# Edge pass of a graph layer: exponents read from PSUM, turns of 12 batches, two small operations moved to ScalarE

**Profile.** How to read it: one execution, slowest core, us unless ns; L and a number is a source line. 1 busy time by engine, 2 the same in 40 slices (tenths; PEclk the granted TensorE clock), 3 DMA queues, 4 the chain that set the end, 5 groups by cost and what they waited for, 6 DMA issues and landing times. The chain is left out here.

```text
span 2894.4 us, 57278 instructions
## 1 busy us (share of the span) xinstructions
PE 2050.4 (71%) x12411; PEld 1696.8 (59%) x12412; DVE 1861.5 (64%) x4137; ACT 1198.5 (41%) x3065; POOL 1314.7 (45%) x1309
## 2 busy tenths in 40 slices
PE   0294704777777777777777775443499999999995
PEld 0263502555555555555555554443499999999994
DVE  4678587988889988989988988641133333333331
ACT  0163542555555555545555554112233333333331
POOL 3021006777777777777777775017422222122221
PEclk9597957999999999999999998556699999999997
DMA  6236426766666666666666664327422222222223
GB/s 176 83 141 171 122 74 189 194 190 186 191 194 191 195 191 192 193 183 194 195 192 192 192 195 136 106 98 252 164 37 37 37 35 36 35 37 37 37 35 102
DMA packets 259038, 393.23 MB, mean 136 GB/s; under 512 B 44366, under 2 KB 207289, under 8 KB 258679
## 3 DMA queue, kind: packets, MB, share of 16 engines
q1 hardware_dynamic: 189659, 227.31, 26.5%
q0 software_dynamic: 62912, 158.45, 22.3%
q10 hardware_dynamic: 6348, 6.40, 0.7%
HBM read 315.93 MB, written 82.50 MB: 138 GB/s over the span
## 5 line engine op out<-in xcount | busy, mean ns | idle before, releaser
L731 POOL DMA_INDIRECT rows<-h_rows,row_idx x880 | 958.4, 1089 | 311.0 <-issue 264.9
L845 PE MATMUL ps_sum<-weighted,onehot_f 128*128 128x264 f32 x1760 | 495.9, 429 | 329.1 <-ACT onehot_f L770 252.4
L845 PEld LDWEIGHTS ps_sum<-weighted,onehot_f 128*128 128x128 f32 x1760 | 343.0, 205 | 417.8 <-DVE acc L937 251.7
L755 ACT ACTIVATE enc<-ps_enc 128x512 f32<-128x512 f32 x440 | 261.5, 594 | 643.7 <-PE ps_enc L820 625.4
L1762 POOL DMA_INDIRECT node_out<-e_out,node_row x105 | 163.1, 1553 | 628.7 <-ACT e_out L1837 619.0
L833 PE MATMUL ps_hd<-hd,onehot 128*128 128x264 bf16 x2640 | 382.0, 282 | 25.7 <-DVE prod L914 12.0
L1793 PE MATMUL e_ps_ht<-e_rows_t,w_now 128*128 128x128 f32 x3360 | 394.1, 276 | 0.0
L1793 PEld LDWEIGHTS e_ps_ht<-e_rows_t,w_now 128*128 128x128 f32 x3360 | 385.1, 193 | 0.3 <-ACT e_rows_t L1829 0.3
L1803 PE MATMUL e_ps_y<-w_t,hidden_t 128*128 x1680 | 379.9, 379 | 0.0
L1899 DVE TENSOR_SCALAR hidden_t<-e_ps_ht,b_cols 128x128 f32<-128x128 f32 x420 | 118.4, 344 | 401.1 <-PE e_ps_ht L1793 400.9
L1803 PEld LDWEIGHTS e_ps_y<-w_t,hidden_t 128*128 128x128 f32 x1680 | 311.0, 190 | 39.3
(11 more groups left out here) (350 smaller groups left out, 2441.8 us busy)
## 6 DMA issues: line engine op xcount, KB each, us to landing
hd<-hd_part_rows SPq DMA_DIRECT2D x440, 198.0 KB
loc_row<-local_rows SPq DMA_DIRECT2D x110, 256.0 KB
w_in<-in_W SPq DMA_DIRECT2D x16, 1024.0 KB
rows<-h_rows,row_idx POOLq DMA_INDIRECT x880
list_rows<-zero_rows SPq DMA_DIRECT2D x53, 260.0 KB, 7.5
e_rows<-list_rows SPq DMA_DIRECT2D x106, 130.0 KB
hd_part_rows<-h_parts SPq DMA_DIRECT2D x49, 198.0 KB, 2.0
h_rows<-h_row SPq DMA_DIRECT2D x49, 136.0 KB, 1.7
```

The source lines that it names most:

```text
L731: pool.indirect_dma_start(rows[s][:, v, :], None, k.h_rows[:, :], bass.IndirectOffsetOnAxis(ap=src_idx[s][:, v:v + 1], axis=0)).then_inc(r ...
L755: nc.scalar.activation(enc[:, p % 2].rearrange("p v (h d) -> p v h d", d=HW)[:, :, :, 0:D], ps_enc[:, :, :].rearrange("p v (h d) -> p v h ...
L845: last = nc.tensor.matmul(ps_sum[p % 2][:, 0:ROW], onehot_f[:, b, :], weighted[:, b, :], start=v == 0, stop=v == 1)
```

**Old kernel.**

- median of 3 runs: 2895.06 us (2886.08 to 2897.09)
- the profiled execution: 2896.13 us, span 2894.4 us
- busy share of the span: PE 71%, DVE 64%, ACT 41%, POOL 45%
- from 1130 to 1280 us (inside the edge pass): of 150 us: PE 111.87, DVE 132.41, ACT 74.59, POOL 110.33 busy; granted TensorE clock 0.93, DMA share 0.68
- from 1280 to 1430 us: of 150 us: PE 110.84, DVE 136.75, ACT 79.22, POOL 110.89 busy; granted clock 0.97
- first `weighted` of four steps in a row: starts at 1215.74, 1243.20, 1266.62 and 1291.08 us
- `fade_by_h` on DVE (L979): 220 ns each; the next operation starts 0.14 us after it

**Reference program.**

```python
def _L0_gnn_ref(x, W, a_src, a_dst, edge_W, edge_b, bias, edge_attr, edge_index):
    N, H, D = 6250, 8, 32
    h = (x @ W.T).reshape(n, H, D)
    src, dst = (edge_index[0], edge_index[1])      # 100,000 edges, sorted by dst
    h_src = h[src]
    h_dst = h[dst]
    alpha = jnp.einsum('ehd,hd->eh', h_src, a_src) + jnp.einsum('ehd,hd->eh', h_dst, a_dst)
    enc = jax.nn.relu(edge_attr @ edge_W.T + edge_b).reshape(-1, H, D)
    alpha = alpha + jnp.sum(enc * h_dst, axis=-1)
    alpha = jnp.where(alpha >= 0, alpha, 0.2 * alpha)
    amax = jax.ops.segment_max(alpha, dst, num_segments=n)
    ex = jnp.exp(alpha - amax[dst])
    denom = jax.ops.segment_sum(ex, dst, num_segments=n)
    attn = ex / jnp.maximum(denom[dst], 1e-10)
    out = jax.ops.segment_sum(h_src * attn[..., None], dst, num_segments=n)
    return out.reshape(n, H * D) + bias
...
x = x + graph_attention(xn, ...) + linear_attention(xn, ...)
x = x + experts(_layernorm(x), ...)
```

**Modification.** The exponents are no longer copied from PSUM into `ex`; VectorE weights with `ps_ex` directly. So everything that writes to that PSUM bank now waits for a quarter of the weighting, ScalarE's `rise` waits for the last one, and `ex_t` is turned behind it. ScalarE's copy `ex` is gone; ScalarE gets the copy of the row indices (from GpSimd) and `fade_by_h`, the rescaling factor spread over the heads (from VectorE), which stands directly behind `fade`. On VectorE the first addition to `alpha` moves ahead of the rescaling of `acc`; the subtraction of one in the rescaling is replaced by a table `not_first`. The gather of a batch may start when the first quarter of the old rows has been weighted, where it waited for the fourth. The loop body has 12 batches: 4 turns, and the last four batches are written out.

```diff
-TURNS = (NBATCH - 4) // 3
+LONG = 12
+TURNS = (NBATCH - 4) // LONG
+TAIL = 3 + LONG * TURNS
...
             def gather(n, s):
-                pool.wait_ge(weighted_ready, n * 4 + 4)
-                pool.sem_inc(pool_seen, 1)
-                nc.gpsimd.tensor_copy(src_idx[s][:, :], k.src_col[:, bass.ds(n * VB, VB)]).then_inc(idx_ready, 1)
+                pool.wait_ge(weighted_ready, n * 4 + 1)
                 pool.wait_ge(idx_ready, n + 1)
...
+            def sources(n, s):
+                act.wait_ge(weighted_ready, n * 4 + 1)
+                nc.scalar.copy(src_idx[s][:, :], k.src_col[:, bass.ds(n * VB, VB)]).then_inc(idx_ready, 1)
...
                 nc.scalar.activation(ex_t[:, :], shifted[:, :], ACT.Exp).then_inc(exp_ready, 1)
+                act.wait_ge(weighted_ready, m * 4 + 12)
                 nc.scalar.activation(rise[:, :], ps_ends[:, 1:2], ACT.Relu, scale=-1.0, bias=best[:, 0:1]).then_inc(rise_ready, 1)
                 act.wait_ge(rise_ready, m + 1)
                 nc.scalar.activation(fade[:, :], rise[:, :], ACT.Exp, scale=-1.0).then_inc(fade_ready, 1)
-
-            def turned_back(m, s):
-                act.wait_ge(ex_turned, m + 2)
-                act.wait_ge(weighted_ready, m * 4 + 4)
-                nc.scalar.copy(ex[:, s].rearrange("p v h -> p (v h)"), ps_ex[:, :]).then_inc(ex_ready, 1)
+                act.wait_ge(fade_ready, m + 1)
+                act.wait_ge(fade_met, m + 1)
+                nc.scalar.activation(fade_by_h[:, :], k.ident[:, 0:H], ACT.Copy, scale=fade[:, 0:1]).then_inc(fade_spread, 1)
...
                         if met and q == 3 and pair == 0:
                             exponents(n - 1)
+                        if ahead and q == 0 and pair == 1:
+                            sources(n + 1, (j + 1) % 3)
...
             with act.Fori(0, TURNS) as it:
-                for j in range(3):
-                    batch(it * 3 + (3 + j), j, True, True, True)
+                for j in range(LONG):
+                    batch(it * LONG + (3 + j), j % 3, True, True, True, True)
...
             def turn_logits(m, s):
...
+                pe.wait_ge(weighted_ready, m * 4 + 10)
...
             def meet_ends(m):
                 pe.wait_ge(ends_ready, m + 1)
+                pe.wait_ge(weighted_ready, m * 4 + 11)
...
             def meet_fades(m):
                 pe.wait_ge(sel_ready, m + 1)
+                pe.wait_ge(fade_spread, m + 1)
                 pe.wait_ge(faded, m + 1)
-                pe.wait_ge(ex_ready, m + 2)
+                pe.wait_ge(weighted_ready, m * 4 + 13)
...
             def weigh(m, q, s):
                 if q == 0:
-                    dve.wait_ge(ex_ready, m + 2)
+                    dve.wait_ge(ex_turned, m + 2)
...
-                                        ex[:, s, 4 * q:4 * q + 4, :].unsqueeze(3).to_broadcast([P, 4, H, HW]), ALU.mult).then_inc(weighted_ready, 1)
+                                        ps_ex[:, 4 * q * H:(4 * q + 4) * H].rearrange("p (v h) -> p v h", h=H).unsqueeze(3).to_broadcast([P, 4, H, HW]), ALU.mult).then_inc(weighted_ready, 1)
...
-                nc.vector.scalar_tensor_tensor(sums, ps_fade[:, :].unsqueeze(2).to_broadcast([P, H, HW]), 1.0, sums, ALU.add, ALU.mult).then_inc(faded, 1)
+                nc.vector.scalar_tensor_tensor(sums, ps_fade[:, :].unsqueeze(2).to_broadcast([P, H, HW]), k.not_first[:, bass.ds(m, 1)], sums,
+                                               ALU.add, ALU.mult).then_inc(faded, 1)
...
             def first_rows(m):
-                nc.vector.tensor_scalar(row_sel[:, :], k.iota_row[:, :], k.first_at[:, bass.ds(m, 1)], None, ALU.is_equal)
-                dve.wait_ge(fade_ready, m + 1)
-                nc.vector.scalar_tensor_tensor(fade_by_h[:, :], k.ident[:, 0:H], fade[:, 0:1], k.ident[:, 0:H], ALU.mult, ALU.subtract).then_inc(sel_ready, 1)
+                dve.wait_ge(fade_met, m + 1)
+                nc.vector.tensor_scalar(row_sel[:, :], k.iota_row[:, :], k.first_at[:, bass.ds(m, 1)], None, ALU.is_equal).then_inc(sel_ready, 1)
...
+                    if met and q == 0:
+                        add_sources(n - 1, s1, turn if j > 0 else turn - 1)
                     if q == 0 and old:
                         fade_first(n - 2, tiles[0])
                         first = tiles
                     if met and q == 0:
-                        logits(n - 1, s1, turn if j > 0 else turn - 1)
+                        leak(n - 1, s1)
```

More of the change, by code:

```diff
@@ L65 @@
 R = 8
-TURNS = (NBATCH - 4) // 3
-assert NT % G == 0 and NT % R == 1 and E < EROWS * EW and VB * H == P and NBATCH == 3 * TURNS + 4
+LONG = 12
+TURNS = (NBATCH - 4) // LONG
+TAIL = 3 + LONG * TURNS
+assert NT % G == 0 and NT % R == 1 and E < EROWS * EW and VB * H == P and LONG % 3 == 0 and NBATCH > TAIL
 class Ctx:
@@ L643, in edge_pass @@
         alpha = sb("alpha", [P, 3, VB, H])
-        ex = sb("ex", [P, 3, VB, H])
         weighted = sb("weighted", [P, 8, ROW])
@@ L674, in edge_pass @@
             sem("logits_step"), sem("logits_ready"), sem("logits_turned"), sem("best_step"), sem("ends_ready"), sem("ends_met"))
-        shifted_ready, rise_ready, exp_ready, fade_ready, ex_turned, ex_ready = (
-            sem("shifted_ready"), sem("rise_ready"), sem("p_exp_ready"), sem("fade_ready"), sem("ex_turned"), sem("ex_ready"))
-        sel_ready, fade_met, faded = sem("sel_ready"), sem("fade_met"), sem("faded")
+        shifted_ready, rise_ready, exp_ready, fade_ready, ex_turned = (
+            sem("shifted_ready"), sem("rise_ready"), sem("p_exp_ready"), sem("fade_ready"), sem("ex_turned"))
+        sel_ready, fade_spread, fade_met, faded = sem("sel_ready"), sem("fade_spread"), sem("fade_met"), sem("faded")
         weighted_ready, away_ready, onehot_f_ready, summed, added = (
@@ L709, in _ @@
             bring_edges(0, 0)
[L710 to L713, removed]
+            with sp.Fori(0, TURNS) as it:
+                for j in range(LONG):
+                    batch(it * LONG + j, j % 3, False)
+            for n in range(LONG * TURNS, NBATCH):
+                batch(n, n % 3, n == NBATCH - 1)
         @block.gpsimd
@@ L732, in gather @@
                                             bass.IndirectOffsetOnAxis(ap=src_idx[s][:, v:v + 1], axis=0)).then_inc(rows_in[s], 16)
[L734 to L737, removed]
+            with pool.Fori(0, TURNS) as it:
+                for j in range(LONG):
+                    gather(it * LONG + j, j % 3)
+            for n in range(LONG * TURNS, NBATCH):
+                gather(n, n % 3)
         @block.scalar
@@ L746, in _ @@
             act.sem_inc(faded, 1)
-            act.sem_inc(ex_ready, 1)
             act.sem_inc(weighted_ready, 12)
@@ L778, in exponents, with batch @@
                 nc.scalar.activation(fade[:, :], rise[:, :], ACT.Exp, scale=-1.0).then_inc(fade_ready, 1)
-            def turned_back(m, s):
-                act.wait_ge(ex_turned, m + 2)
-                act.wait_ge(weighted_ready, m * 4 + 4)
-                nc.scalar.copy(ex[:, s].rearrange("p v h -> p (v h)"), ps_ex[:, :]).then_inc(ex_ready, 1)
-            def batch(n, j, new, met, old):
+                act.wait_ge(fade_ready, m + 1)
+                act.wait_ge(fade_met, m + 1)
+                nc.scalar.activation(fade_by_h[:, :], k.ident[:, 0:H], ACT.Copy, scale=fade[:, 0:1]).then_inc(fade_spread, 1)
+            def batch(n, j, new, met, old, ahead):
                 for q in range(4):
@@ L795, in batch @@
                         hot_rows(n - 2, q)
-                if met:
-                    turned_back(n - 1, (j + 2) % 3)
             act.sem_inc(ex_turned, 1)
+            act.sem_inc(fade_met, 1)
             act.sem_inc(onehot_f_ready, 1)
-            batch(0, 0, True, False, False)
-            batch(1, 1, True, True, False)
-            batch(2, 2, True, True, True)
-            with act.Fori(0, TURNS) as it:
-                for j in range(3):
-                    batch(it * 3 + (3 + j), j, True, True, True)
-            batch(NBATCH - 1, 0, True, True, True)
-            batch(NBATCH, 1, False, True, True)
-            batch(NBATCH + 1, 2, False, False, True)
+            for s in range(3):
+                sources(s, s)
+            batch(0, 0, True, False, False, False)
+            batch(1, 1, True, True, False, False)
+            batch(2, 2, True, True, True, True)
+            with act.Fori(0, TURNS) as it:
+                for j in range(LONG):
+                    batch(it * LONG + (3 + j), j % 3, True, True, True, True)
+            for n in range(TAIL, NBATCH):
+                batch(n, n % 3, True, True, True, n < NBATCH - 1)
+            batch(NBATCH, NBATCH % 3, False, True, True, False)
+            batch(NBATCH + 1, (NBATCH + 1) % 3, False, False, True, False)
         @block.tensor
@@ L861, in turn_back @@
                 pe.wait_ge(exp_ready, m + 1)
-                pe.wait_ge(ex_ready, m + 1)
                 nc.tensor.transpose(ps_ex[:, :], ex_t[:, :], k.ident[:, :]).then_inc(ex_turned, 1)
@@ L892, in _ @@
```

(22 more changed lines are left out.)

**Predicted.** VectorE was taken to set the edge pass's pace, so only its idle time and operations count. Terms of -65, +57, +5 and -30 made about -33 us, giving 2862 us, 8 times in 10 between 2812 and 2900 us.

**After the run.** Run time went up by 2.8%.

The changed kernel took 2974.34 us (median of 4 runs, 2972.41 to 2976.41) against 2895.26 us: ratio 1.028, 95% interval 1.0256 to 1.0303. It is slower by 79 us. The profiled execution took 2972.41 us, span 2970.7 us.

The account below looks back on a forecast made before the run.

Parts of the forecast that it names:

- stops at the ends of turns: Edge pass: VectorE stands still 3.3 us at each turn's end; some 12 of 16 stops go with long turns, 40 us saved.
- the rescaling's wait for the addition: VectorE's rescaling waits 0.4 us a step behind the addition before it; the addition to alpha fills that gap, 18 us saved.
- `fade_by_h` off VectorE: The rescaling factor leaves VectorE, 0.14 us a step, 7 us saved.
- the last product waits for `enc`: Rise starts later, delaying the second enc; VectorE's product waits 1.1 us in each of about 52 steps, 57 us given back.
- the fetches of the next step: First fetch of the next step comes later, +5 us; fewer turn-end stops, slow collections and late fetches, 30 us saved.
- The step that failed: Last terms of the sum: VectorE's stall absorbs most of the fetch shift, +5 us; fewer turn-end stops save 30 us.
- The absorbing: VectorE's own stall absorbs most of the shift of one-hot tiles, collection and next fetch, so only 5 us are added.
- The 30 us: Saved with the turn-end stops: their lower-clock collections, late fetches (about 1 us a turn) and slow restarts, overlap counted.
- the strongest way to the other side: TensorE waits longer before the last collection, runs at the lower clock every step, 1.7 us more each; about 2915 us.
- slower as a whole: The whole kernel gets slower; chance 0.12, against 0.68 for faster by over 0.5% and 0.20 for within 0.5%.
- The 25 us: Length of an edge-pass step, about 25 us, of which about 21.5 us are VectorE's own operations back to back.
- The savings I named: On VectorE: turn-end stops 40 us, the rescaling's wait 18 us, the factor's operation 7 us; together about 65 us.

**Why the prediction was wrong.**

The forecast was 2862 us (2812 to 2900) and faster; the kernel took 2974.3 us against 2895.3 us, 79 us slower.

**The main cause.** The change reads the exponents straight from PSUM, and with it makes ScalarE's `rise`, the first of the small operations that make the rescaling factor, wait for the last weighting of a step. That one wait, added alone to the kernel before, took it to 2969.9 us, +77 us. It acts in two ways. VectorE's last product waits for ScalarE, 52.8 us in all against 4.3 us. And TensorE, which waits on ScalarE ahead of the step's last collection, falls to its lower clock in nearly every step (48 of 49 last collections took over 2.4 us, 14 of 49 before): the collection takes up to 3.89 us instead of 2.05 us, the next fetch is late, and VectorE's waits for fetches rise from 28.1 to 114.1 us. With 16 matmuls of constants in TensorE's idle time ahead of that collection, and every wait of the change kept, the changed kernel took 2872.3 us: collections at 2.05 us, fetch waits 17.9 us, granted clock 0.99 instead of 0.90. So 102 us hang on the lower clock.

The Trainium skill, "TensorE: Matmul & The Clock Gate", section "A second HAM failure mode: psum-queue depth-cycling", says of another kernel that an engine that idles briefly and often between groups of matmuls goes back and forth between its two clocks and loses throughput by it. The changed kernel's trace agrees: idle times of 1.1 to 2.3 us ahead of each collection, and weight loads at 3.14 us for eight in the one place and 1.63 us in the next.

**The sum, term by term**, by the waits from 600 to 1900 us:

| term | said | measured |
|---|---|---|
| stops at the ends of turns | -40 us | 52.6 to 12.7 us: -40 |
| the rescaling's wait for the addition | -18 us | idle ahead of it 20.5 to 6.9 us, the operation itself 433 to 492 ns in 50 steps (+3): -11 |
| `fade_by_h` off VectorE | -7 us | gone; not measured alone (all of VectorE's busy time in the pass: 1149.8 to 1144.1 us) |
| the last product waits for `enc` | +57 us | 4.3 to 52.8 us: +48.5 |
| the fetches of the next step | +5 and -30 us | 28.1 to 114.1 us: +86 |

With -7 us taken for the third row the right column gives +77 us; the edge pass grew by 74.9 us. The stops and the wait for `enc` came out as said or nearly so, and the rescaling gave 11 of its 18 us. The step that failed is the last: that VectorE's own stall would absorb TensorE's delay, so that the fetches cost 5 us, and that fewer stops would give 30 us back. Together the two were 111 us off. The absorbing held only at the full clock: with the gap filled the fetch wait is 0.31 us a step, and in the written-out steps ahead of the loop, where the changed kernel's collections stayed fast, it is 0.32 to 0.46 us; behind most slow collections it is 1.7 to 3.0 us. The 30 us could not have come: all of VectorE's waiting for fetches was 28.1 us, and with long turns alone it stayed at 29.2 us, though slow collections fell from 14 to 7 of 49. The lower clock in every step was named as the strongest way to the other side, but slower as a whole had a chance of 0.12 only.

**The other side was mis-sized too.** It was put at 2915 us, with 1.7 us for each slow collection. In the changed kernel 114.1 us of fetch waits stand behind 48 slow collections, about 2.4 us each, since the low clock lasts into the next encoding and fetch (granted clock 0.50 from 1203.30 to 1209.00 us, the collection ending at 1207.15 us). The 34 slow collections that were new make about 80 us by that. And the 30 us of savings, which did not come, were still inside the 2915 us.

**The baseline was read from one odd turn.** A step of the kernel before was taken as 25 us, from steps that start at 1215.74, 1243.20, 1266.62 and 1291.08 us. The whole pass has 54 steps in 1281.9 us, 23.7 us each; in that turn two of the three last collections were slow, where most turns have one. The 25 us enter no term of the sum, but they leave more room for waits between VectorE's operations than there was: the waits for fetches are 28.1 us in 50 steps, about 0.6 us a step.

**What of the gain was real.** The savings I named came out once both losses were gone: with `rise` issued behind the second `enc` and the gap filled the changed kernel took 2820.0 us, 65 us less than the kernel before with its gap filled (2884.9 us); the prediction had put what the change removes at 65 us. That the two agree so closely is partly chance: stops gave 45 us, the rescaling's wait 14 us, VectorE's own operations 11 us and the old wait for `enc` 4 us, while fetches cost 13 us more. And they are a package. Long turns alone took the kernel before to 2897.8 us, a ratio of 1.0013: stops fell from 52.6 to 10.2 us, and VectorE then waited 50.0 us for gathered rows, with GpSimd at 23.5 us for one batch. In the runs that also have the earlier gather and the index copy on ScalarE, VectorE never waits for rows; that these two make the long turns pay is the likely reading, and neither was tried alone.

**What stays open.** What makes the clock drop in one step and not in the next. With `rise` moved behind `enc` the gap ahead of the last collection was 1.26 us, shorter than gaps of 1.71 us behind which the kernel before kept its clock, and yet 37 of 49 collections were slow; with long turns alone it was 1.55 us in most steps, and only 7 of 49 were. TensorE's idle time in a whole step, summed, does not sort the kernels either: from its busy time between 500 and 1750 us it is 6.3 us a step in the changed kernel and just as much with long turns alone, and 5.4 us with `rise` moved. No run here isolates what counts. How much of the 65 us belongs to the PSUM reading was not tried alone either (the weighting itself takes 1245 ns from PSUM and 1249 ns from SBUF), nor was `fade_by_h` on ScalarE: with it the last product waits 1.07 us for `enc`, without it, with the wait added to the kernel before, about 0.8 us.

**What to carry to other kernels.**

When a change delays an engine that feeds TensorE by a microsecond a step, look at how close TensorE's clock is to dropping before booking the delay as absorbed: some slow collections in the trace before (here 14 of 49) say that it drops already, and then a wait of 1 us can cost 3. When one buffer is saved by reading its source directly, list everything else that uses that bank, and put the operations that now have to wait behind those on the critical path, not ahead of them; the changed kernel gave back 79 us for such a swap of order. And take a step's time from the whole pass, never from one turn.

**What the runs showed of the hardware.**

- Useless work made the kernel faster: 16 matmuls of 256 columns, about 1.9 us of TensorE in each step, took 102 us off 2974 us by keeping the clock at 0.99.
- VectorE's stop at the end of a loop turn is as long for a body of 12 batches as for one of 3 (2.8 to 4.4 us in the runs with long turns, 2.70 to 4.27 us in the kernel before), so what it costs goes with the number of turns. In the kernel before TensorE idles 2.9 to 4.5 us with each stop, and the first collection behind it took 3.0 to 3.9 us instead of 2.05 us.
- VectorE reads the factors of a 128x1056 product from PSUM as fast as from SBUF: 1245 ns against 1249 ns.
